# First clip and addition ahead of a remainder, and a batch's norm chain one pair later, in an adaLN transformer block

## The edit

VectorE's order at the start of a pair: the inverse sums, the first clip and the first addition now come ahead of the old pair's last remainder (`low_prob(back, 4)`), which stood first. On TensorE, the last part of the old pair's values, which reads that remainder, comes after the second group of scores. The four residual tiles of the batch before, one in each slot of pair 0, are spread as two in pair 0 (slots 1 and 3) and two in pair 1 (slots 0 and 1); statistics, deviation and norm of both chains come one pair later, and so do GpSimd's Newton steps, modulation, store and load, and SyncE's store. GpSimd's scatters move from pairs 0, 1, 6, 7 to 1, 2, 3, 7. At the start of a batch, ScalarE copies the latents before the first rotated query instead of after it, and the copy into `ck32` waits for an earlier step of the sums.

```diff
--- before.py
+++ after.py
@@ -401,7 +401,7 @@
                     if p < NPAIR - 1 and not (last and p == NPAIR - 2):
                         done(sp, "q_mm", 2 * (pair + 1) + 1)
                         pair_weights((p + 2) % NPAIR)
-                    if p == 0 and not first:
+                    if p == 1 and not first:
                         store_x1(b - 1)
                     if p > 0 and not (last and p == NPAIR - 1):
                         done(sp, "o_mm", 8 * (pair - 1) + 7)
@@ -629,20 +629,20 @@
                     low_prob(pair, 2)
                     low_prob(pair, 3)
                     sum_back(pair)
-                    if p in (0, 1, 6, 7):
-                        n = b * SCAT_B + p % 6 + (p // 6) * 2
-                        if p > 0 or not first:
+                    if p in (1, 2, 3, 7):
+                        n = b * SCAT_B + (p - 1 if p < 4 else 3)
+                        if p > 1 or not first:
                             scattered(n - 1)
                         scatter(n)
-                    if p == 2 and not first:
+                    if p == 3 and not first:
                         newton_x(b - 1)
-                    if p == 3 and not last:
+                    if p == 4 and not last:
                         newton(b + 1)
-                    if p in (4, 5) and not first:
-                        modulate(b - 1, (2 * p - 8, 2 * p - 7))
-                    if p == 5 and not first:
+                    if p in (5, 6) and not first:
+                        modulate(b - 1, (2 * p - 10, 2 * p - 9))
+                    if p == 6 and not first:
                         store_tokens(b - 1, True)
-                    if p == 6 and not first:
+                    if p == 7 and not first:
                         load_residual(b)
 
             newton(0)
@@ -766,13 +766,13 @@
                 pair = b * NPAIR
                 need(act, "down_mm", b * 3 + 1)
                 copy(cq[:, 0, :], QP, "cq_hi")
-                high_rope(pair, 0)
                 need(act, "down_mm", b * 3 + 2)
                 act.activation(ckT[:, 0, :], SB[0], ACT.Copy)
-                done(act, "esum", 2 * pair - 1)
+                done(act, "esum_step", 2 * pair - 2)
                 copy(ck32, SB[0], "ck32")
                 if not first:
                     high_attn(pair - 1, 1)
+                high_rope(pair, 0)
                 high_query(pair, 0, 0)
                 high_query(pair, 1, 0)
                 need(act, "kr_fold", b + 1)
@@ -1065,13 +1065,13 @@
                         project(back, 1 - u, 0)
                         values(back, 2)
                         project(back, 1 - u, 1)
-                        values(back, 3)
                     elif not first:
                         project(back, 1, 6)
                     if p == 0:
                         need(pe, "ckt_lo", b + 1)
                     scores(pair, u, 1)
                     if p > 0:
+                        values(back, 3)
                         project(back, 1 - u, 2)
                     elif not first:
                         project(back, 1, 7)
@@ -1457,21 +1457,23 @@
 
             def aside(b, p, t, first, last):
 
-                if p == 0 and not first:
-                    residual(b - 1, t)
-                if p == 1 and not first:
+                if p == 0 and t in (1, 3) and not first:
+                    residual(b - 1, t // 2)
+                if p == 1 and t < 2 and not first:
+                    residual(b - 1, t + 2)
+                if p == 2 and not first:
                     statistics_x(b - 1, t)
-                if p == 2:
+                if p == 3:
                     if t == 0 and not first:
                         deviation_x(b - 1)
                     if not last:
                         statistics_of(b + 1, t)
-                if p == 3:
+                if p == 4:
                     if t == 0 and not last:
                         deviation_of(b + 1)
                     if not first:
                         normalise_x(b - 1, t)
-                if p == 5 and not last:
+                if p == 6 and not last:
                     normalise(b + 1, t)
 
             def batch(b, first, last):
@@ -1485,11 +1487,11 @@
                     fresh = b if p == 1 else None
 
                     if p > 0:
-                        low_prob(back, 4)
                         inverse_sums(back, 1 - u, 0)
                     clip(pair, u, 0)
                     if p > 0:
                         add_out(back, 1 - u, 0, fresh)
+                        low_prob(back, 4)
                         add_out(back, 1 - u, 1, fresh)
                     elif not first:
                         add_out(back, 1, 6, None)
```

## What the kernel has to compute

```python
h = _layernorm(x) * (1 + ca) + sa
c_Q, c_KV = h @ W_DQ.T, h @ W_DKV.T                  # 128 latents
q = concat(c_Q @ W_UQ.T, rope(c_Q @ W_QR.T))         # 16 heads, 128 + 64
k = concat(c_KV @ W_UK.T, rope(h @ W_KR.T)); v = c_KV @ W_UV.T
scores = clip(q @ k.T, -80, 80), causal
x = x + ga * ((softmax(scores / sqrt(192)) @ v) @ W_O.T)
h = _layernorm(x) * (1 + cb) + sb
x = x + gb * (h @ W.T + sparse contribution of the two best experts)
```

## Baseline

| | |
|---|---|
| median of 3 runs | 2251.97 us (2249.2 to 2260.72) |
| profiled execution, its own time | 2246.67 us, span 2245.0 us |
| TensorE matmul busy | 1867.4 us (83%) |
| VectorE busy | 1526.2 us (68%) |
| ScalarE busy | 833.4 us (37%) |
| GpSimd busy | 1038.9 us (46%) |
| mean granted TensorE clock | 0.895 |

### Profiler output for the unedited kernel

How to read it: one execution, slowest core, us unless ns; L and a number is a source line. 1 busy time by engine, 2 the same in 40 slices (tenths; PEclk the granted TensorE clock), 3 DMA queues, 4 the chain that set the end, 5 groups by cost and what they waited for, 6 DMA issues and landing times. The chain is left out here.

```text
span 2245.0 us, 31238 instructions
## 1 busy us (share of the span) xinstructions
PE 1867.4 (83%) x8882; PEld 1516.8 (68%) x8882; DVE 1526.2 (68%) x2677; ACT 833.4 (37%) x1387; POOL 1038.9 (46%) x1124
## 2 busy tenths in 40 slices
PE   5646799889889988998998899899899677999860
PEld 5214587678767766876777687677678676887640
DVE  2424588887687778878777877888788767323446
ACT  0013344334434433443453444445345342333220
POOL 0101455457356635745663574467358431224434
PEclk9757899999999999999999999999999655999985
DMA  4476522313321322232232223223123542456877
GB/s 135 153 258 213 146 76 76 104 57 104 110 76 57 128 85 76 88 118 65 75 128 76 85 85 119 66 76 127 66 76 119 186 155 75 155 166 210 281 258 247
DMA packets 135333, 278.17 MB, mean 124 GB/s; under 512 B 20584, under 2 KB 43752, under 8 KB 134888
## 3 DMA queue, kind: packets, MB, share of 16 engines
q1 hardware_dynamic: 112912, 215.51, 28.2%
q0 software_dynamic: 22240, 60.44, 9.1%
HBM read 209.12 MB, written 66.79 MB: 123 GB/s over the span
## 5 line engine op out<-in xcount | busy, mean ns | idle before, releaser
L867 PE MATMUL ps<-arena 128*128 128x512 f32 (+1 forms) x1280 | 509.7, 398 | 116.7 <-DVE work L1352 49.9
L868 PE MATMUL ps<-arena 128*128 128x512 f32 (+1 forms) x1280 | 487.9, 381 | 0.0
L869 PE MATMUL ps<-arena 128*128 128x512 f32 (+1 forms) x1280 | 486.0, 380 | 0.0
L550 POOL TENSOR_TENSOR arena<-small,arena 128x512 fp32r<-128x512 f32 x192 | 282.3, 1471 | 431.6 <-ACT small L747 431.6
L745 ACT ACTIVATE arena<-small 128x512 fp32r<-128x512 f32 x320 | 202.1, 632 | 692.9 <-DVE small L1322 688.5
L867 PEld LDWEIGHTS ps<-arena 128*128 128x128 f32 x1280 | 251.4, 196 | 219.9 <-issue 78.5
L1352 DVE SCALAR_TENSOR_TENSOR work<-ps,rl,work 128x512 f32<-128x512 f32 x480 | 348.8, 742 | 33.0 <-PE ps L869 31.1
L869 PEld LDWEIGHTS ps<-arena 128*128 128x128 f32 x1280 | 249.8, 195 | 45.9
L868 PEld LDWEIGHTS ps<-arena 128*128 128x128 f32 x1280 | 251.6, 197 | 34.9
L1322 DVE SCALAR_TENSOR_TENSOR small<-ps,con 128x512 f32<-128x512 f32 x320 | 217.1, 678 | 79.3 <-PE ps L945 79.1
L710 ACT ACTIVATE arena<-ps 128x512 fp32r<-128x512 f32 (+1 forms) x304 | 168.3, 572 | 164.3 <-PE ps L869 123.8
(11 more groups left out here) (233 smaller groups left out, 3325.9 us busy)
## 6 DMA issues: line engine op xcount, KB each, us to landing
arena<-head_o SPq DMA_DIRECT2D x64, 1024.0 KB, 4.8
hw<-head_w SPq DMA_DIRECT2D x64, 512.0 KB, 3.6
pair_d<-small SPq DMA_DIRECT2D x78, 256.0 KB, 2.1
work<-in_x SPq DMA_DIRECT2D x8, 1024.0 KB, 7.1
head_o<-arena SPq DMA_DIRECT2D x16, 512.0 KB, 3.0
work<-in_x POOLq DMA_DIRECT2D x8, 1024.0 KB, 6.2
table_d<-zeros SPq DMA_DIRECT2D x4, 2048.0 KB, 16.2
x_d<-work SPq DMA_DIRECT2D x8, 1024.0 KB, 4.3
```

The source lines that it names most:

```text
L550: pool.tensor_tensor(prob[:, g, 1, :], expo[:, g, :], prob[:, g, 0, :].bitcast(F32), ALU.subtract).then_inc(s["e_lo_pool"], 1)
L867: pe.matmul(o, wgt(0), act_(0), start=first, stop=False)
L868: pe.matmul(o, wgt(1), act_(0), start=False, stop=False)
L869: return pe.matmul(o, wgt(0), act_(1), start=False, stop=last)
```

## On the chip

Run time went up by 1.6%.

The changed kernel takes 2291.24 us (median of 4 runs, 2288.87 to 2297.5) against 2251.73 us for the kernel before; the ratio is 1.0163, with a 95% interval of 1.014 to 1.0187. The profiled execution took 2288.87 us, span 2287.3 us. The same 2677 VectorE instructions are busy 1559.7 us instead of 1526.2 us. TensorE's same 8882 matmuls are busy 1892.1 us instead of 1867.4 us, at a mean granted clock of 0.890 instead of 0.895: more than half of the 42 us between the two profiled spans.

What follows compares the result with a forecast made beforehand. The prediction took TensorE to bound pairs without asides and VectorE's order to bound pairs with them. Gains of about 16, 3 and 3 us, summed to 22 us and partly discounted, gave 2232 us, range 2207 to 2256.

Steps and rivals of the forecast that it cites:

- The residual tiles: In pair 0, two of four residual tiles leave, so most of the 4.6 us wait and the low clock go.
- The shift: Pair 1 gets tiles but loses statistics, the rest fills pair 6's slack; with the tiles' departure, net about 16 us.
- The order: At the start of a pair, the old remainder's 0.67 us fills a gap behind the first clip; 3 us gained.
- The other side: TensorE waits 0.5 us in each of 56 pairs, residuals only move the stall into pair 1: 2266 us; slower 0.12.
- The latents' earlier copy: At the start of a batch, ScalarE's earlier copy may give some tenths per batch, about 3 us.

## Looking back

### Why the prediction was wrong: a remainder moved beside GpSimd's scatter

The prediction was 2232 us, about 20 us faster: 22 us of gains, a little discounted. The kernel became 39.5 us slower.

**The main cause, shown.** The change moves one VectorE instruction, the old pair's last remainder (L1328), from before the first clip to behind the first addition. Together with the new chains (VectorE's side work for the batch, one pair later), this instruction lies, at the beginning of pair 2 in six of eight batches, on GpSimd's work: the issue of the scatter of pair 1, an addition and a subtraction. It takes 3.74 us, against 0.68 us where it is undisturbed, and TensorE, which needs it for the values, waits 2.0 us for it. The collision is not new but worse: before the change the same instruction took 2.67 us at this point, and TensorE waited 0.9 us. All 128 instructions of that line took 128.4 us before and 149.4 us after.

Two runs show it from either side. With only that instruction back in its old place the kernel takes 2271.9 us, ratio 1.0038 (interval 1.0018 to 1.0057) instead of 1.0163, and the line takes 130.1 us. With the instruction in its new place and only GpSimd's scatter moved from pair 1 to pair 0, the instruction takes 0.68 us, the line 134.1 us and the kernel 2267.5 us, ratio 1.0025 (1.0007 to 1.0042). By the ratios this collision carries 1.25 and 1.38 points of the 1.6%. Those two ratios are against other runs of the kernel before, though, which took 2261 us and not 2252. Side by side on one chip, the kernel that keeps the collision (with the other scatters put back) has 1.0128 and the one with that instruction put back 1.0038. So its share is 0.9 to 1.4 points, 19 to 24 us of the 39.5.

Neither half does it alone: the new order without the new chains has a ratio of 0.9998, and there the scatter's issue is over before the remainder starts, which then takes 1.36 us. That run also limits a rival, that moving the scatter repairs what the kernel before had paid all along: it shortened the 2.67 us to 1.36 us, and gained nothing. The kernel before with the scatter moved was not run.

The size has two parts. Six waits of 2.0 us are 12 us. The rest is seen in the pairs behind. Here are pairs 3 to 5 in two batches of the kernel after, both with the remainder of 3.74 us, and then in a batch of the kernel with the scatter moved:

```profile
core 0: us, PE busy (x) PEld busy (x) DVE busy (x) ACT busy (x) POOL busy (x), PEclk, DMA share, GB/s
1088.40:1158.40 70.00, 63.91 (x300) 52.41 (x299) 56.11 (x99) 28.24 (x48) 40.94 (x61) 0.93 0.19 64
1290.30:1357.60 67.30, 59.84 (x300) 48.45 (x299) 56.64 (x99) 28.25 (x48) 40.69 (x61) 1.00 0.20 68
872.20:939.60 67.40, 59.87 (x300) 48.50 (x300) 56.74 (x100) 28.25 (x48) 40.76 (x61) 1.00 0.21 68
```

The same 300 matmuls take 4 us more at a mean clock of 0.93 than at 1.00 (2.4 GHz throughout). Of the third to seventh batch, all with the collision, four have 0.93 there and take 70.0 to 70.1 us, and one has 1.00; with the scatter moved four have 1.00 and one 0.98. Four batches by 2.6 us are 10 us, so the two parts make 22 us. The lower clock mostly follows the 2.0 us wait, but one batch escapes it, and no run shows why.

**Step by step.** Two steps failed, and each had the wrong sign.

- *The residual tiles: two of four leave pair 0, so most of the wait of 4.6 us and of the low clock go.* Right in direction, under half in size: the wait for the second query's remainder fell to 2.6 us, and in the mean of the second to seventh batch the latents (the batch's first steps) and pair 0 went from 41.9 to 38.2 us. But of the 4.0 us that TensorE idles less in pair 0, 3.0 us come back in pair 1. The prediction had named this, that the residuals only move the stall, and set it aside.
- *The shift: pair 1 receives tiles but loses its statistics, the rest fills the slack of pair 6, a net gain of 16 us.* This step failed. With the chains a pair later and the old order, the kernel is 0.83% slower (interval 0.49 to 1.16%). There the latents and pair 0 are 2.5 us shorter a batch, and pairs 4 to 6 together 4.9 us longer (63.2 to 68.1 us): pairs 4 and 6 were free of side work before, now only pair 5 is. I had counted the tiles' departure in full and their arrival hardly at all. Spent slack is not the whole of it: with all four residual tiles kept in pair 0 two pairs stay free, and the loss is the same (ratio 1.0084) at a granted clock of 0.882 to 0.884, against 0.886 to 0.893 before. Why the chains cost that stays open.
- *The order: the remainder's 0.67 us fills a gap behind the first clip, 3 us gained.* This step failed, and it holds the main cause. I took the instruction's duration from the start of pair 6, where GpSimd was not in its way; at that very place it takes 1.77 us after the change, and in pair 2 3.74 us. The trace of before held the warning: the same line is 1003 ns in the mean over 128 instructions, so a third of its time was already collisions, and in pair 2 it took 2.67 us.
- *The other side: TensorE waits in each pair for the later values and the attention remainder, 2266 us.* VectorE does wait (54.9 us in all before the attention remainder, up to 1.1 us a time), but it is no loss: its idle time before the clips, for TensorE's scores, fell from 79.1 to 39.5 us in exchange, and the later values alone give a ratio of 1.0011 (0.9988 to 1.0035). The sum was loose as well: 0.5 us in 56 pairs are 28 us, which makes 2280 us and not 2266.
- *The latents' earlier copy, about 3 us gained.* No run takes it apart.

What remains without the collision, 0.25 to 0.4% in two runs, is less than the 0.83% that the chains cost with the old order; no run takes that apart either. Putting the scatters back beside the chains alone gave 1.0046 (1.0018 to 1.0074), too near to tell.

**Which instructions grew.** It follows their operands. Over the whole trace after, the clip (L1322) took 650 to 693 ns in all 320 cases and the addition (L1352) 731 to 753 ns in all 480; both read PSUM. The remainder L1328, with two inputs in SBUF, took 671 to 3824 ns. The Trainium skill, "GPSIMD Engine Reference", section 1 (Specifications), says that GpSimd shares its SBUF interfaces with VectorE and contends with its instructions that have two SBUF inputs or run in a two-port mode. This case's trace agrees, with those numbers; how long such an instruction is held, the section doesn't say, and the trace does.

### What to carry to other kernels

- When an instruction of VectorE that reads two tensors from SBUF is moved, look at what GpSimd does at the new place, in the trace, before taking its duration from the old one. A mean well above the shortest time of the same form is the sign (1003 against 671 ns here). So is a look at every place where it stands: it took 0.67 us in pair 6 and 2.67 us in pair 2 of the same trace.
- Parts of a change are not additive when they shift engines against each other: here 0.0 and 0.8% made 1.6%. Undoing one line beside the rest told more than trying it alone.
- Work moved out of a stalled stage into a stage with slack may be paid there: splitting the residual tiles made pair 0 2.7 us shorter and pair 1 3.7 us longer. Count the arrival as carefully as the departure.
- A wait of TensorE can cost more than its length: here 12 us of waits at one place went with a loss of 19 to 24 us, and the pairs behind ran at a granted clock of 0.93 instead of 1.00 in four of five batches.

### What was unexpected of the hardware

One VectorE instruction with two SBUF inputs can be held through two GpSimd instructions in a row: 3.74 us for a 0.68 us instruction, beside an addition of 1.92 us and a subtraction of 1.88 us. GpSimd's instructions stretch too, from 1.3 us to 1.9 us, so both engines lose time. The end has a pattern: each of the 39 remainders of L1328 over 1 us in the trace before, and of the 51 in the trace after, ends 0.54 to 0.56 us after the end of a GpSimd instruction, other than a DMA issue, that it overlaps. It looks as if its work is done only once GpSimd is through; that reading is not shown beyond these times. The scatter's issue (1.69 us) by itself was not seen to hold it: in the trace before 11 remainders overlap with such an issue alone, by up to 0.3 us, and take 0.68 to 0.69 us. A longer overlap with the issue alone was not seen, so its part stays open. What is seen is that it moves GpSimd's work: the addition starts 0.05 us after the remainder with this scatter in pair 1, and 1.95 us ahead of it with the scatter in pair 0.
